# Value products of cross-attention for eight heads at once, weight chunks on two semaphores, and a replanned order of work

**Trace summary.** How to read it: one execution, slowest core, us unless ns; L and a number is a source line. 1 busy time by engine, 2 the same in 40 slices (tenths; PEclk the granted TensorE clock), 3 DMA queues, 4 the chain that set the end, 5 groups by cost and what they waited for, 6 DMA issues and landing times.

```text
span 685.6 us, 11997 instructions
## 1 busy us (share of the span) xinstructions
PE 645.6 (94%) x4396; PEld 441.0 (64%) x4396; DVE 495.8 (72%) x878; ACT 402.6 (59%) x563; POOL 169.1 (25%) x196
## 2 busy tenths in 40 slices
PE   6899999999998999979899799999998999999997
PEld 6767778869873347864334335467876534696886
DVE  6999875836797633778989879454869985485754
ACT  4754754755625776543566567966452668537553
POOL 4632259601401000401020496200400100112200
PEclk9999999999998999998989989999999999999999
DMA  7312000000660011184365000000085100000000
GB/s 253 134 29 81 1 7 4 12 1 5 204 175 2 3 49 47 50 210 123 133 184 141 3 3 3 3 1 1 33 226 145 34 2 3 2 1 1 1 32 31
DMA packets 21375, 40.67 MB, mean 59 GB/s; under 512 B 2656, under 2 KB 8448, under 8 KB 21056
## 3 DMA queue, kind: packets, MB, share of 16 engines
q1 hardware_dynamic: 21320, 39.91, 20.0%
HBM read 24.93 MB, written 14.97 MB: 58 GB/s over the span
## 4 chain that ended last, share of the span: by engine, by line
PE 71%; DVE 16%; POOL 3%; issue 3%; DMA 2%; ACT 2%; SPq 1%; DVEq 0%; ACTq 0%; POOLq 0%
PE banks L1073 22%; PE banks L1265 13%; PE banks L1325 9%; DVE negmax L1569 7%; PE banks L1220 6%; PE banks L1178 4%; PE banks L1091 3%; PE banks L1275 3%; PE banks L1193 2%; PE banks L1143 2%; PE banks L1234 2%; POOL wn_a L1060 2%; PE banks L1284 1%; PE banks L1202 1%; DVE rowz L1536 1%
## 5 line engine op out<-in xcount | busy, mean ns | idle before, releaser
L1446 ACT ACTIVATE probs<-banks 128x1024 f32<-128x1024 f32 x160 | 155.5, 1024 | 51.2 <-PE banks L1220 38.5
L1569 DVE TENSOR_REDUCE negmax<-banks 128x2 f32<-128x1024 f32 x128 | 150.3, 1218 | 27.3 <-PE banks L1178 27.1
L1038 POOL TENSOR_TENSOR x<-x,rows 128x256 f32<-128x256 f32 x80 | 61.2, 797 | 103.5 <-DVE rowz L1536 103.5
L1265 PE MATMUL banks<-probs,vx 128*32 128x512 f32 x512 | 73.3, 647 | 1.4 <-ACT probs L1446 0.9
L1017 POOL TENSOR_SCALAR vareps<-meanvar 128x4 f32<-128x4 f32 x20 | 6.0, 302 | 268.1 <-DVE meanvar L1528 267.6
L1178 PE MATMUL banks<-k_stack,q_stack 48*128 48x512 f32 x256 | 57.4, 479 | 10.2 <-DVE negmax L1569 8.6
L1647 DVE TENSOR_TENSOR hid_lo<-hid,hid_hi 128x512 fp32r<-128x512 f32 x64 | 46.7, 730 | 24.8 <-ACT hid_hi L1470 24.6
L1220 PE MATMUL banks<-q_stack,k_stack 50*128 50x512 f32 x256 | 55.7, 486 | 7.2 <-DVE negmax L1569 5.3
L1220 PEld LDWEIGHTS banks<-q_stack,k_stack 50*128 50x128 f32 x256 | 24.4, 198 | 53.5 <-issue 52.2
L1470 ACT CAST hid_hi<-hid 128x512 fp32r<-128x512 f32 x64 | 39.5, 620 | 28.9 <-DVE hid L1640 28.0
L1178 PEld LDWEIGHTS banks<-k_stack,q_stack 48*128 48x128 f32 x256 | 24.1, 189 | 46.2 <-issue 43.5
(11 more groups left out here) (186 smaller groups left out, 1478.0 us busy)
## 6 DMA issues: line engine op xcount, KB each, us to landing
k_stack<-k_sa SPq DMA_DIRECT2D x32, 192.0 KB, 4.3
q_stack<-q_sa SPq DMA_DIRECT2D x32, 192.0 KB, 4.0
k_sa<-k_parts SPq DMA_DIRECT2D x8, 512.0 KB, 3.5
q_sa<-qx_rows SPq DMA_DIRECT2D x8, 512.0 KB, 3.4
raw1b<-in_w_dram SPq DMA_DIRECT2D x6, 512.0 KB, 3.5
x<-in_x_dram SPq DMA_DIRECT2D x4, 512.0 KB, 6.4
raw<-in_w_dram SPq DMA_DIRECT2D x2, 1024.0 KB, 10.5
raw1a<-in_w_dram SPq DMA_DIRECT2D x8, 256.0 KB, 2.7
```

What stands on the lines that cost most here:

```text
L1038: nc.gpsimd.tensor_tensor(xs[b][:, t, :], xs[b][:, t, :], rows[:, r, :], ALU.add).then_inc(S(f"biased{b}"), 1)
L1265: mm = nc.tensor.matmul(bank(pv)[VW * j:VW * j + VW, :], lhs, rhs, start=(kt == 0), stop=last, tile_position=(r, VW * j))
L1446: nc.scalar.activation(probs[:, first % NP:first % NP + 2, :], o, ACT.Exp, scale=SCALE).then_inc(release((st, b)), 1)
L1569: nc.vector.tensor_reduce(negmax[b][:, t, c:c + 3:2], o, AX.X, ALU.max, negate=True).then_inc(release((st, b)), 1)
```

**Old kernel.**

- time, median of 3 (lowest to highest): 693.29 us (691.69 to 694.87)
- profiled execution: time, span: 687.41 us, 685.6 us
- mean granted TensorE clock: 0.972
- TensorE busy: 645.6 us, 94%
- VectorE busy: 495.8 us, 72%
- ScalarE busy: 402.6 us, 59%
- GpSimd busy: 169.1 us, 25%
- share of the chain that ended last: PE 71%, DVE 16%, POOL 3%, issue 3%

**Task.**

```python
def _L0_xattn_ref(x, y, ...):
    q = (layernorm(x) @ Wq)...                    # 16 heads of 16
    kv = (layernorm(y) @ Wkv)...                  # 64 context rows
    attn = softmax(einsum('bhqd,bhkd->bhqk', q, k) * scale)
    o = einsum('bhqk,bhkd->bhqd', attn, v)
    x = x + (o @ Wproj + bproj)
    h = gelu(layernorm(x) @ W1 + b1)
    return x + (h @ W2 + b2)

def _L1_xattn_ref(x, context, ...):
    # linear(x, w) = x @ fake_quant_w(w).T
    x = cross_attn(layernorm(x), layernorm(x), q1_w, k1_w, v1_w, o1_w, o1_b) + x
    x = cross_attn(layernorm(x), context, q2_w, k2_w, v2_w, o2_w, o2_b) + x
    return geglu_ff(layernorm(x), ff1_w, ff1_b, ff2_w, ff2_b) + x
```

**Change tried.**

1. The value products of cross-attention take eight heads at once: eight matmuls with 64x32 tiles, in four column groups and two row groups, into two banks, one bank for each row group. They wait for the exponentials of two units. ScalarE copies both banks with one instruction. The rows of two output weights are permuted on the host to match.
2. Chunks of layer 1's weights are loaded with two semaphores, so that two are under way.
3. `order()` treats transfers as one queue at 300 KB per us beside their latencies; some durations of transfers, `LEAN` and the whole `SHIFT` table are new. The order of the tasks on every engine follows from them.

```diff
+SMALL_RAW = [f"raw:{n}" for n in range(QSMALL)]
...
+RATE = 300.0
+
+
+def transfer(key):
+    eng, st, b = key
+    name = st.split(":")[0]
+    if eng != SP_:
+        return 0.0
+    kb = {"raw": 256 if st in SMALL_RAW else 512, "qr": 384, "kr": 384, "ql": 768, "kl": 768, "nl": 16, "negr": 16,
+          "ctxl": 96, "rows": 128, "ones": 64, "store": 512}.get(name, 0)
+    return kb / RATE
...
-        small = n < QSMALL
-        after = [add(SP_, f"raw:{n}", 0, 0.5, 3.0 if small else 4.0, after)]
-        add(DVE_, f"stats:{n}", 0, 1.25 if small else 2.35, DVE_LAT, after)
+            first = [(PE, f"down0:{M - 1}", b) for b in range(B)]
+        chunks.append(add(SP_, f"raw:{n}", 0, 0.45, 2.2, first + chunks[-2:]))
+        add(DVE_, f"stats:{n}", 0, 1.25 if n < QSMALL else 2.35, DVE_LAT, chunks[-1:])
...
-        free_ = [(PE, f"val:{users[i - 2][0]}:3:0", users[i - 2][1])] if i >= 2 else []
+        free_ = [(PE, f"val:{users[i - 2][0]}:1:0", users[i - 2][1])] if i >= 2 else []
...
-                add(SP_, lo_, b, 0.95, 3.6, [(DVE_, lo_, b)], give=[("parts", kind, m, b)] if kind == "k" else [])
+                add(SP_, lo_, b, 0.95, 1.7, [(DVE_, lo_, b)], give=[("parts", kind, m, b)] if kind == "k" else [])
                 for h2 in range(2):
-                    add(SP_, f"{res}:{h2}", b, 0.95, 3.7, [(SP_, lo_, b)] + (gone if kind == "q" else
+                    add(SP_, f"{res}:{h2}", b, 0.95, 2.1, [(SP_, lo_, b)] + (gone if kind == "q" else
...
-            add(SP_, f"nl:sa:{qd}", b, 0.5, 2.0, [(ACT_, st, b)], give=[("neg", "sa", b, qd)])
-            add(SP_, f"negr:sa:{qd}", b, 1.0, 2.1, [(SP_, f"nl:sa:{qd}", b)])
+            add(SP_, f"nl:sa:{qd}", b, 0.4, 2.1, [(ACT_, st, b)], give=[("neg", "sa", b, qd)])
+            add(SP_, f"negr:sa:{qd}", b, 0.95, 2.1, [(SP_, f"nl:sa:{qd}", b)])
...
-            st = f"val:{inst}:{u}:0"
-            add(PE, st, b, 0.95, PE_LAT, [(ACT_, *previous[1:])] + ([(PE, f"val:{inst}:{u - 1}:0", b)] if u else
-                                                                    [(ACT_, f"cv:{inst}", b)]), claim=[("pv", inst, b, u)],
-                give=["probs"] * 2)
-            add(ACT_, st, b, 0.49, ACT_LAT, [(PE, st, b)], free=[("pv", inst, b, u)])
-        return outputs(inst, b, [(ACT_, f"val:{inst}:{u}:0", b) for u in range(4)])
+            if u % 2:
+                m = u // 2
+                st = f"val:{inst}:{m}:0"
+                add(PE, st, b, 0.95, PE_LAT, [(ACT_, *previous[1:])] + ([(PE, f"val:{inst}:{m - 1}:0", b)] if m else
+                                                                        [(ACT_, f"cv:{inst}", b)]),
+                    claim=[(f"pv:{inst}:{m}", b, 0), (f"pv:{inst}:{m}", b, 1)], give=["probs"] * 4)
+                add(ACT_, st, b, WIDE_EXP, ACT_LAT, [(PE, st, b)], free=[(f"pv:{inst}:{m}", b, 0), (f"pv:{inst}:{m}", b, 1)])
+        return outputs(inst, b, [(ACT_, f"val:{inst}:{m}:0", b) for m in range(F)])
...
-LEAN = 0.072
+LEAN = 0.14
...
-        finish[k] = end = start + occ + lat
+        sent = transfer(k)
+        if sent:
+            rings = max(start + 0.45, rings) + sent
+        finish[k] = end = (max(start + occ, rings) if sent else start + occ) + lat
...
-                    if n:
-                        sp.wait_ge(S("raw1_loaded"), 16 * n)
+                    if n >= 2:
+                        sp.wait_ge(S(f"raw1_loaded{n % 2}"), 16 * (n // 2))
                     o = OFF1[QN[i]] + a
-                    loaded(raw1_of(i)[0][:, a:a + w_], w1_in[:, o:o + w_], "raw1_loaded")
+                    loaded(raw1_of(i)[0][:, a:a + w_], w1_in[:, o:o + w_], f"raw1_loaded{n % 2}")
...
+                elif name == "val":
+                    inst, m = rest[0], int(rest[1])
+                    pv = (f"pv:{inst}:{m}", b)
+                    o = claim(pe, pv)
+                    if m == 0:
+                        drained(pe, (f"cv:{inst}", b))
+                    drained(pe, (f"exp:{inst}:{2 * m + 1}:0:0", b))
+                    first = [tiles[(f"exp:{inst}:{2 * m + i}:0:0", b)] for i in range(2)]
+                    for c in range(4):
+                        for hl in range(2):
+                            h, r = 8 * m + 2 * c + hl, NK * hl
+                            mm = nc.tensor.matmul(o[VW * c:VW * c + VW, hl, :], vc[b % 2][r:r + NK, h * VS:h * VS + VW],
+                                                  probs[r:r + NK, (first[c // 2] + c % 2) % NP, :], start=True, stop=True,
+                                                  tile_position=(r, VW * c))
+                    mm.then_inc(done(pv), 1)
...
                 elif name == "val":
-                    inst, qd = rest[0], int(rest[1])
-                    o = filled(act, ("pv", inst, b, qd))
-                    dst = o_sa[b % 2][:, 2 * qd, :] if inst == "sa" else probs[:, tiles["o", inst, b, qd] % NP, :]
-                    nc.scalar.copy(dst, o).then_inc(release(("pv", inst, b, qd)), 1)
+                    inst, m = rest[0], int(rest[1])
+                    pv = (f"pv:{inst}:{m}", b)
+                    o = filled(act, pv)
+                    first = tiles["o", inst, b, m] % NP
+                    nc.scalar.copy(probs[:, first:first + 2, :], o).then_inc(release(pv), 1)
...
-                    dve.wait_ge(S("raw1_loaded"), 16 * (n + 1))
+                    dve.wait_ge(S(f"raw1_loaded{n % 2}"), 16 * (n // 2 + 1))
...
+    order_ = (h_ // 8 * 8 + h_ % 4 * 2 + h_ // 4 % 2)[:, None] * HD + d_
+    a["L0_xattn_Wproj"] = a["L0_xattn_Wproj"][order_.reshape(-1)]
+    a["L1_xattn_o2_w"] = a["L1_xattn_o2_w"][:, order_.reshape(-1)]
```

More of the change, by code:

```diff
@@ L103, in graph @@
                        ([(DVE_, f"w0lo:{i - 1}", 0)] if i else []))
-    after = [(ACT_, "cv:xa", 1)]
+    first, chunks = [(ACT_, "cv:xa", 1)], []
     for n in range(NCH):
         if n == QSMALL:
-            after = after + [(PE, f"down0:{M - 1}", b) for b in range(B)]
-        small = n < QSMALL
-        after = [add(SP_, f"raw:{n}", 0, 0.5, 3.0 if small else 4.0, after)]
-        add(DVE_, f"stats:{n}", 0, 1.25 if small else 2.35, DVE_LAT, after)
+            first = [(PE, f"down0:{M - 1}", b) for b in range(B)]
+        chunks.append(add(SP_, f"raw:{n}", 0, 0.45, 2.2, first + chunks[-2:]))
+        add(DVE_, f"stats:{n}", 0, 1.25 if n < QSMALL else 2.35, DVE_LAT, chunks[-1:])
     for i, (n0, n1) in enumerate(HALVES):
@@ L363, in order @@
     engine[PE] = 7.0
+    rings = 16.0
     ready = {k: 0.0 for k in tasks if not missing[k]}
@@ L467 @@
     "pe": {
[L468 to L473, removed]
[3 rows of a table removed]
@@ L477 @@
[L477 to L480, removed]
[5 rows of a table removed]
-        "q:xa": (-0.387, -0.142, 0.804, -0.241), "q:xb": (-1.526, 0.068, 0.078, 0.51), "spread": (0.229, 0, 0, 0),
-        "v:sa": (0, 0.779, 0.442, 0.642), "val:sa": (-0.286, 0.015, 0, 0.014),
@@ L488 @@
-        "val:xa": (-0.053, 1.021, 0.01, -0.182), "val:xb": (-0.062, 0.495, 0.533, 0),
+        "ck:xa": (0, 0.239, -11.806, -1.047), "ck:xb": (2.317, -0.021, -2.552, -0.052),
+        "ctx:xa": (0.693, -7.665, -0.069, -0.858), "ctx:xb": (1.147, -0.055, 3.135, -5.255),
+        "cv:xa": (-4.722, -0.341, -3.176, 0.166), "cv:xb": (-0.498, -6.868, -0.158, -3.71),
+        "down0": (0.953, 1.891, 0.083, 0.025), "down1": (1.956, 0.332, 1.648, 1.18),
+        "exp:sa": (0, 0.123, 0.113, -0.044), "exp:xa": (-6.8, -0.884, -0.196, -0.266),
@@ new lines @@
+        "exp:xb": (-2.457, 2.011, 0.707, 1.894), "ext": (0.134, 0, 0, 0), "gate": (-2.001, 0.43, 0.503, 1.2),
[3 rows of a table added]
+        "max:sa": (0, 0.122, 0.113, -0.045), "max:xa": (-4.917, 0.092, -0.726, -2.401),
+        "max:xb": (0.406, 0.759, 0.106, -7.53), "mlp0": (-0.045, -0.024, 0.096, 0.02),
+        "mlp1": (-0.283, 0.311, -0.173, 0.257), "neg:sa": (0.05, 0.111, 0.041, 0),
+        "neg:xa": (-1.259, -0.832, -2.058, -0.01), "neg:xb": (-7.825, -3.347, -3.38, 7.646),
[5 rows of a table added]
+        "q:xa": (-0.339, -0.231, 0.084, -3.039), "q:xb": (0.191, 0.452, -0.068, 1.409), "spread": (0.292, 0, 0, 0),
@@ L489 @@
+        "v:sa": (0.035, 0.586, 0.245, 0.59), "val:sa": (0.286, 0.469, 0.655, 0.196),
+        "val:xa": (-1.895, -0.527, -3.563, 2.989), "val:xb": (2.197, 3.387, -1.328, 3.18),
     },
     "act": {
[L491 to L494, removed]
@@ L495 @@
-        "exp:xb": (-0.421, 0.371, -0.5, -3.233), "gate": (0.609, -0.08, 0.471, 2.536),
[7 rows of a table removed]
[L503 to L507, removed]
@@ L508 @@
-        "val:xa": (-0.386, 0, 0.144, -4.859), "val:xb": (0.76, 0.077, -0.583, 0.029), "w0hi": (0.668, 0, 0, 0),
+        "ck:xa": (-0.024, 0.744, 0.3, -0.087), "ck:xb": (0.311, 2.62, 0, -4.493), "ctx:xa": (2.677, 0, 0, 1.441),
+        "ctx:xb": (-4.693, 1.989, 0.03, -0.433), "cv:xa": (0.182, 0.446, 0.212, -0.198),
+        "cv:xb": (-1.117, -1.642, 1.346, -1.968), "exp:sa": (-29.43, 0.18, -0.047, 0.034),
+        "exp:xa": (0.598, -0.083, 1.031, -0.672), "exp:xb": (0.143, 2.786, 2.825, 0.28),
@@ new lines @@
```

(113 more changed lines are left out.)

**Effect.** The edit saved 4.4% of the run time.

The kernel after takes 662.1 us (660.31 to 665.05) where the kernel before takes 692.97 us in the same comparison; the ratio is 0.9557, 95% interval 0.951 to 0.9603. A second comparison of the same two kernels gave 665.66 and 687.89 us, ratio 0.9645, interval 0.959 to 0.970. The profiled execution's span went from 685.6 to 658.5 us, 27.1 us less. The forecast of 680.5 us was less than half of the way that the medians of the first comparison show.

A forecast was written before the change was run, and what follows sets the result against it. TensorE was taken to bound the cross-attention stretches, with room only in mid self-attention, where VectorE's maxima end the waits. 693.3 - 11.5 (products) - 0.5 (semaphore) - 1 (order) = 680.3 us; predicted 680.5, range 671 to 690.

The forecast's parts named there:

- The cross-attention value products get twice as fast: Cross-attention on TensorE: eight tiles per pass cut a batch's product from 3.6 to 1.8 us, 14.4 us over eight products.
- Four fifths of the product's saving reach the end, 11.5 us: Cross-attention: of TensorE's 14.4 us, part turns into waits behind the wider copy; 0.8 is kept, 11.5 us.
- The wide copy on ScalarE costs nothing: ScalarE: 32 narrow copies become 16 wide ones; ScalarE isn't the bound, so no change in time.
- Chunks on two semaphores, 0.5 us at most: Weight chunks overlap, but the POOL rounding starts behind VectorE's ffb, not a load; 0.5 us saved at most.
- The new order, 1 us saved with 8 us either way: Every stage touched; likeliest effect 1 us saved in the self-attention stretch, widest uncertainty, 8 us either way.
- the new order opens new VectorE waits in self-attention: Self-attention, where TensorE loses 13.4 of 100 us: replanned order costs 15 us more, ending at 696 us; no separate chance.
- upper and lower tiles of one column group don't stream together: Second rival, cross-attention value products: nothing saved on TensorE, about 692 us; no separate chance given.
- the prediction had estimated 0.26 us: Value products' weight loader: eight loads per pass take about 0.26 us, still fitting under the pass's 0.43 us.

**Why the prediction was wrong, point by point.**

**The main cause.** The largest part of the gain is the new order of the work, which the prediction put at 1 us. The new sequence with the old four-head products took 675.4 us beside 689.6 us for the kernel before, 14 us less and 15.0 us less at equal clock. "At equal clock" stands here for spans read off at a mean granted clock of 0.970, from a fit over 65 executions. With the eight-head products the kernel takes 662.1 us, which is another 12.0 us less at equal clock. The whole gain at equal clock is 27.0 us (30.9 and 22.2 us between the medians of the two comparisons). The forecast was 13 us, and its order term alone is 14 us short.

**The cross-attention value products get twice as fast: right.** The forecast was 3.64 to about 1.8 us a batch, 14.4 us of TensorE in all, because eight 64x32 tiles would stream together where four did. The trace shows 1.95 us a batch, and the group's busy time fell from 32.7 to 16.5 us. Upper and lower row groups of one column group do stream together. The Trainium skill, TensorEngine Tiling (Array Packing), section Tiling Modes, lists eight independent tiles of 64x32; the trace agrees, with eight tiles in a pass of 0.43 us that held four.

**Four fifths of the product's saving reach the end, 11.5 us: right in the new sequence, wrong in the old.** In the new sequence the product was worth 12.0 us at equal clock. As a check, issuing each product twice put 13.3 us back on TensorE and the time rose by 11.2 us at equal clock. In the old sequence, though, the same product gave only 5.2 us: TensorE's useful time (busy time less that of the filler matmuls) fell by 13.1 us, and fillers and idle time rose by 9.5. Taking the added fillers away again gave nothing (687.2 us, against 685.6 with them; 682.6 and 682.0 at equal clock), so they had only filled waits. The prediction had one figure for the product, whatever the sequence; 6.8 of the 27.0 us come only with both together. Which waits took the product's time in the old sequence was not traced.

**The wide copy on ScalarE costs nothing: not contradicted.** The 16 wide copies take 1014 ns each, 15.8 us of busy time in all, where 32 narrow ones took 18.5 us. It was not tested by itself.

**Chunks on two semaphores, 0.5 us at most: right.** With the chunks one by one the kernel after took 664.0 us, against its own 662.1 and 665.7 us in two comparisons. At equal clock it is 1.2 us faster, so nothing is left for the semaphore.

**The new order, 1 us saved with 8 us either way: the step that failed.** The prediction had the row that mattered: between 300 and 400 us TensorE was busy only 86.6 us and VectorE 89.0. It read that row as a risk (an order that opens new waits) and set the likeliest gain near zero, without a sum behind the 1 us. But the waste (span less useful time) in the self-attention stage could be read: 398.70 us of span, 375.02 us of TensorE busy, 18.66 of that filler, so 398.70 - 375.02 + 18.66 = 42.3 us without useful work. The new sequence with the old products brought the same 356.4 us of useful work down to 386.0 us of span, waste 29.6 us. That is 12.7 us in this stage alone; the stage ahead of it grew by 1.0 us and the last one stayed (99.9 and 99.8 us). The 8 us either way that it allowed for the order was about half of the 15 us measured, in a kernel with 80 us of waste in all (685.6 us of span less 605.2 of useful TensorE time).

**What in the order did it: read from the traces, not isolated.** Two things changed in the self-attention stage. The first is VectorE's busy time, by 50 us, before and then after:

```profile
250.00:300.00 50.00, 28.16 (x57) 1.00 0.31 88
300.00:350.00 50.00, 43.63 (x65) 0.87 0.52 151
350.00:400.00 50.00, 45.32 (x66) 0.94 0.31 81
400.00:450.00 50.00, 34.79 (x61) 0.98 0.01 3
```
```profile
250.00:300.00 50.00, 43.91 (x60) 0.87 0.40 109
300.00:350.00 50.00, 39.58 (x64) 0.93 0.47 129
350.00:400.00 50.00, 40.29 (x70) 1.00 0.01 3
400.00:450.00 50.00, 32.23 (x74) 1.00 0.01 1
```

The old sequence left VectorE half idle at 250 to 300 us and then crowded; the new one spreads its work. The second is the place of the extremes of the six large weight chunks, twelve reductions of 1.21 us. They moved from the stretch of 330 to 373 us to that of 246 to 282 us. Both are the stretches where VectorE is busiest in their kernel (43.6 and 45.3, then 43.9 of 50 us), so that the move as such relieved VectorE is not shown. TensorE's waits for VectorE's maxima, in the two matmul groups that have them, are 13.9 us in the kernel before, 8.1 us in the kernel after, and 8.1 us too with the new sequence and the old products. So the order took 5.8 us of them, about half of the 12.7 us of waste that this stage lost. A third candidate is a transfer: in the chain of waits of the kernel before stands one write of `q_sa` of 9.10 us, issued right behind four transfers for `q_stack`, eight for `k_stack` and the other half of `q_sa`; the old planner assumed a latency of 3.6 us for it.

```profile
296.26 9.10 DMA q_sa<-qx_rows
305.59 1.38 DVE rowz L1536 x4
306.97 1.14 DVE negmax L1569
```

How the 15 us divide among these is open, as the sequences were exchanged only whole. So is which of the planner's changes (the transfers as one queue, the durations, `LEAN`, the table of shifts) made the better sequence.

**The rivals.** That the new order opens new VectorE waits in self-attention (696 us) did not come; the stage got 20.5 us shorter. That upper and lower tiles of one column group don't stream together (692 us) is refuted by the 1.95 us a batch.

**What to carry to other kernels.**

Before costing a new order of work, subtract filler from an engine's busy time and add up its waste (span less that useful time) stage by stage: that is the most that an order can win, here 80 us, of which it took 15 with the old products. The busy share hides it, as filler counts as busy. A shorter task in a fixed schedule may give little (5 us of 13 here, against 12 in the sequence planned with the new length), so the two are to be costed together. The Trainium skill, Perfetto Trace Analysis, section Identifying the Most-Contended Engine, says that the share of matmul busy time doesn't tell how near TensorE is to its limit. The traces agree: at 94% busy before, the same 256 value matmuls could still be done in 16.5 us of busy time in place of 32.7.

**What the runs showed of the hardware that was not expected.**

- Eight weight loads of 64x32 tiles took 0.15 us in a pass where four took 0.13 us (timelines of the two kernels); the prediction had estimated 0.26 us. One load's record is 0.106 to 0.107 us (median), so the loads of a pass overlap nearly in full. That is not special to eight tiles: at the start of a batch's product the kernel before shows the loads of two passes, eight, in 0.15 us, and the kernel after shows sixteen in 0.18 us.

```profile
622.89 0.15 PEld L1265 LDWEIGHTS banks<-probs,vc 64*32 64x32 f32 x8 [0.17 <-issue]
```
```profile
596.14 0.18 PEld L1288 LDWEIGHTS banks<-probs,vc 64*32 64x32 f32 x16 [0.17 <-issue]
```

- The time of this kernel goes with the mean granted clock of the execution: 692.5 us of span at 0.962 and 682.5 us at 0.975 for the kernel before, 664.9 us at 0.960 and 658.5 us at 0.972 for the kernel after. The fit over 65 executions is 4.9 us for 0.01. That is as large as the value of the eight-head products in the old sequence, so two medians of a few executions should be set side by side only with their clocks. In the profiled executions the lower clock comes mostly in stretches where TensorE has gaps: 0.87 at 300 to 350 us before, with TensorE busy 43.4 of 50 us (a mean between the 1.2 and the 2.4 GHz level), and 1.00 in the full stretches on both sides of self-attention. The gaps alone don't settle it: in the kernel after TensorE is busy 46.2 us both at 200 to 250 and at 250 to 300, with the clock at 1.00 and at 0.87. Whether a lower clock makes an execution longer or longer waits lower the clock, the fit does not tell.
